# Pairwise products of a recommendation tower: four samples in one 104x104 matmul, or each sample alone at 26x26 in four column groups

## What was changed

Each sample of a quad is multiplied alone: its 26 columns (every fourth of the quad's 104) against its 26 columns. The four samples of a quad write to the PSUM partitions from 0, 32, 64 and 96, which are four column groups of the array. A PSUM bank now holds 8 quads, at 26 floats each, so a chunk has 8 products in place of 16, and the copies to `z` are 122 partitions x 208 floats. A tenth small table is selected on TensorE in place of being gathered, so 17 tables are gathered. The one-hot ring has 5 places in place of 6, and the ids of the selected tables come in two pieces of 5 in place of three of 3; of the first chunk, the second piece is loaded after the last turn. The places of the steps in the order of a chunk follow the new counts.

```diff
-N_SELECTED = 9
+N_SELECTED = 10
-SET_RING = 6
+SET_RING = 5
-IDS_PIECE = 3
+IDS_PIECE = 5
...
+GROUPS = 4
+WIDTH = QUAD // GROUPS
+GROUP_AT = [P // GROUPS * h for h in range(GROUPS)]
+MG = WIDTH * NG1
+Z_ROWS = GROUP_AT[-1] + MG
-BANK_QUADS = 4
+BANK_QUADS = 8
...
-STEPS = SELECTS + [("turn1", 0), ("layer1", 0)] + PRODUCTS[0:4] + [("turn1", 1), ("layer1", 1)] + PRODUCTS[4:6] + [
-         ("turn1", 2), ("layer2", 0), ("turn1", 3), ("layer2", 1), ("turn1", 4)] + PRODUCTS[6:8] + [
-         ("layer3", 0)] + PRODUCTS[8:]
+STEPS = SELECTS + [("turn1", 0), ("layer1", 0)] + PRODUCTS[0:2] + [("turn1", 1), ("layer1", 1)] + PRODUCTS[2:3] + [
+         ("turn1", 2), ("layer2", 0), ("turn1", 3), ("layer2", 1), ("turn1", 4)] + PRODUCTS[3:4] + [
+         ("layer3", 0)] + PRODUCTS[4:]
...
-ONE_HOT_AFTER = {0: [0, 1, 2], 3: [3, 4], 5: [5]}
+ONE_HOT_AFTER = {0: [0, 1, 2], 1: [3, 4]}
...
-            eng.dma_start(to[s].rearrange("(f g) u -> f g u", g=NG1), of[s:MS:QUAD, s]).then_inc(done, 16)
+            eng.dma_start(to[s].rearrange("(f g) u -> f g u", g=NG1), rows_of(of, s)).then_inc(done, 16)
...
                 for u in range(BANK_QUADS):
                     four = feats[:, n * BANK_QUADS + u, :, :].rearrange("p f s -> p (f s)")
-                    out = ps_g[0:MS, n % G_RING, u * QUAD * NG1:(u + 1) * QUAD * NG1]
-                    mm = pe.matmul(out, four[:, 0:MS], four[:, QUAD:QUAD + MS], start=True, stop=True)
+                    for h, at in enumerate(GROUP_AT):
+                        mm = pe.matmul(ps_g[at:at + MG, n % G_RING, u * MG:(u + 1) * MG], four[:, h:MS:GROUPS],
+                                       four[:, QUAD + h:QUAD + MS:GROUPS], start=True, stop=True)
...
-            src = ps_g[0:MS, n % G_RING, 0:BANK_QUADS * QUAD * NG1].rearrange(
-                "p (u g s) -> p s g u", u=BANK_QUADS, s=QUAD)
-            copy(to[0:MS, :, :, u0:u0 + BANK_QUADS], src).then_inc(done, 1)
+            src = ps_g[0:Z_ROWS, n % G_RING, 0:BANK_QUADS * MG].rearrange(
+                "p (u g w) -> p w g u", u=BANK_QUADS, w=WIDTH)
+            copy(to[0:Z_ROWS, :, :, u0:u0 + BANK_QUADS], src).then_inc(done, 1)
...
-                        if more and i % IDS_PIECE == IDS_PIECE - 1:
+                        if more and i % IDS_PIECE == IDS_PIECE - 1 and not (is_first(k) and i == N_SELECTED - 1):
                             load_ids_rep(k + 1, i // IDS_PIECE)
...
+                        if is_first(k) and i == NT - 1:
+                            load_ids_rep(k + 1, N_SELECTED // IDS_PIECE - 1)
```

More of the change, by code:

```diff
@@ L108 @@
            ("select", 4), ("turn0", 3), ("select", 5), ("turn0", 4), ("select", 6), ("turn1", 0), ("select", 7),
-           ("turn1", 1), ("select", 8), ("turn1", 2)] + PRODUCTS[0:4] + [("turn1", 3)] + PRODUCTS[4:8] + [
-           ("turn1", 4)] + PRODUCTS[8:]
+           ("turn1", 1), ("select", 8), ("turn1", 2), ("select", 9)] + PRODUCTS[0:2] + [("turn1", 3)] + PRODUCTS[2:4] + [
+           ("turn1", 4)] + PRODUCTS[4:]
 SELECTS = [("select", 0), ("select", 1), ("turn0", 0), ("select", 2), ("turn0", 1), ("select", 3), ("turn0", 2),
-           ("select", 4), ("turn0", 3), ("select", 5), ("turn0", 4), ("select", 6), ("select", 7), ("select", 8)]
-STEPS = SELECTS + [("turn1", 0), ("layer1", 0)] + PRODUCTS[0:4] + [("turn1", 1), ("layer1", 1)] + PRODUCTS[4:6] + [
-         ("turn1", 2), ("layer2", 0), ("turn1", 3), ("layer2", 1), ("turn1", 4)] + PRODUCTS[6:8] + [
-         ("layer3", 0)] + PRODUCTS[8:]
+           ("select", 4), ("turn0", 3), ("select", 5), ("turn0", 4), ("select", 6), ("select", 7), ("select", 8),
+           ("select", 9)]
+STEPS = SELECTS + [("turn1", 0), ("layer1", 0)] + PRODUCTS[0:2] + [("turn1", 1), ("layer1", 1)] + PRODUCTS[2:3] + [
+         ("turn1", 2), ("layer2", 0), ("turn1", 3), ("layer2", 1), ("turn1", 4)] + PRODUCTS[3:4] + [
+         ("layer3", 0)] + PRODUCTS[4:]
 STEPS_LAST = STEPS + [("last1", 0), ("last2", 0), ("last3", 0), ("last1", 1), ("last2", 1), ("last3", 1)]
@@ L171, in dlrm_program @@
         z_at = nc.sbuf_base
-        z = sb("z", [P, QUAD * NG1 * NQ])
+        z_area = sb("z_area", [P, max(MG * NQ, 2304)])
+        z = nc.alloc_sbuf_tensor_at("z", [P, MG * NQ], F32, offset=z_at)
         pick = nc.alloc_sbuf_tensor_at("pick", [N_SELECTED, N_SELECTED, P], F32R, offset=z_at)
[L174 to L178, removed]
+        ids_first = nc.alloc_sbuf_tensor_at("ids_first", [N_SELECTED, CHUNK], I32, offset=z_at + 5120)
+        ids_first_r = nc.alloc_sbuf_tensor_at("ids_first_r", [N_SELECTED, CHUNK], F32R, offset=z_at + 6144)
+        ids_wide = nc.alloc_sbuf_tensor_at("ids_wide", [N_SELECTED * CHUNKS, CHUNK], I32, offset=z_at + 7168)
+        ids_narrow = nc.alloc_sbuf_tensor_at("ids_narrow", [N_SELECTED * CHUNKS, CHUNK], I16, offset=z_at + 8192)
+        assert 4 * N_SELECTED * P <= 5120 and N_SELECTED * CHUNKS <= P
         packed = sb("packed", [P, KC, CHUNK])
@@ L202, in dlrm_program, with rows_of @@
                   for j in range(TILES)]
-        z_whole = z[:].rearrange("p (s g u) -> p s g u", s=QUAD, g=NG1)
-        z_half = [z[:, j * QUAD * NG1 * NQ_TILE:][:, 0:QUAD * NG1 * NQ_TILE].rearrange(
-            "p (s g u) -> p s g u", s=QUAD, g=NG1) for j in range(TILES)]
+        z_whole = z[:].rearrange("p (w g u) -> p w g u", w=WIDTH, g=NG1)
+        z_half = [z[:, j * MG * NQ_TILE:(j + 1) * MG * NQ_TILE].rearrange(
+            "p (w g u) -> p w g u", w=WIDTH, g=NG1) for j in range(TILES)]
+        def rows_of(of, s):
+            first = GROUP_AT[s % GROUPS] + s // GROUPS
+            return of[first:GROUP_AT[s % GROUPS] + MG:WIDTH, s // GROUPS]
         ps_ids = [ps_g[:, n, :] for n in range(G_RING)] + [ps_m[:].rearrange("p n s -> p (n s)"),
@@ L277, in store_z @@
         def store_z(eng, to, of, s, done):
-            eng.dma_start(to[s].rearrange("(f g) u -> f g u", g=NG1), of[s:MS:QUAD, s]).then_inc(done, 16)
+            eng.dma_start(to[s].rearrange("(f g) u -> f g u", g=NG1), rows_of(of, s)).then_inc(done, 16)
         def store_last(eng, j, s, done):
-            eng.dma_start(z_last[j][:, s].rearrange("(f g) u -> f g u", g=NG1), z_half[j][s:MS:QUAD, s]
+            eng.dma_start(z_last[j][:, s].rearrange("(f g) u -> f g u", g=NG1), rows_of(z_half[j], s)
                           ).then_inc(done, 16)
```

## The computation

```python
e = jnp.stack([tbl_0[ids[:, 0]], tbl_1[ids[:, 1]], ..., tbl_26[ids[:, 26]]], axis=1)   # 2048 x 27 x 128, fp32
z = jnp.einsum('bfd,bgd->bfg', e, e)[:, _TRIL_I, _TRIL_J]                              # strictly lower triangle
h = jnp.concatenate([z.reshape(2048, -1), dense_ctx], axis=1)                          # 367 columns
h = jnp.maximum(h @ W_top1 + b_top1, 0.0)                                              # 512
h = jnp.maximum(h @ W_top2 + b_top2, 0.0)                                              # 256
y = h @ W_top3
```

## The kernel as it stood

| what | value |
|---|---|
| time, median of 3 runs (lowest to highest) | 395.48 us (394.83 to 395.52) |
| the profiled execution: its own time | 395.5 us |
| its span in the trace | 393.3 us |
| mean granted TensorE clock | 0.983 |
| TensorE matmul busy | 363.4 us (92%), 2993 instructions |
| TensorE weight load busy | 350.8 us (89%) |
| VectorE busy | 238.8 us (61%) |
| ScalarE busy | 145.5 us (37%) |
| GpSimd busy | 279.4 us (71%) |
| DMA | 38.31 MB, mean 97 GB/s |

### Profiler output for the unedited kernel

One profiled execution on the slowest core, in us unless ns is written; L12 is line 12 of the kernel. 1 busy time (PEld: TensorE's weight loads), 2 busy tenths in 40 slices (PEclk: granted clock), 3 DMA queues, 4 the chain that ended last, 5 costly groups with the idle time before them and its releaser, 6 DMA issues.

```text
span 393.3 us, 8315 instructions
## 1 busy us (share of the span) xinstructions
PE 363.4 (92%) x2993; PEld 350.8 (89%) x2993; DVE 238.8 (61%) x266; ACT 145.5 (37%) x353; POOL 279.4 (71%) x311
## 2 busy tenths in 40 slices
PE   2959879999999999899998999899999999999966
PEld 2858769999999999899998999899998999999965
DVE  5998746954499337944499335954389345931312
ACT  6777323433332433333332333324332332424300
POOL 6777777777777777777777777777777777777130
PEclk9988989999999999999999999999999999999989
DMA  8997223432144323432144223432144323322230
GB/s 200 256 224 203 73 64 104 122 98 63 51 136 115 73 55 120 102 93 60 53 130 123 73 55 100 117 88 71 53 129 112 86 52 83 112 74 55 42 59 16
DMA packets 37378, 38.31 MB, mean 97 GB/s; under 512 B 21010, under 2 KB 30412, under 8 KB 37364
## 3 DMA queue, kind: packets, MB, share of 16 engines
q0 software_dynamic: 9568, 19.31, 18.6%
q1 hardware_dynamic: 18227, 14.28, 14.1%
q10 hardware_dynamic: 9569, 4.53, 5.4%
HBM read 32.51 MB, written 5.58 MB: 97 GB/s over the span
## 4 chain that ended last, share of the span: by engine, by line
POOL 47%; PE 28%; issue 17%; DMA 6%; POOLq 1%; DVE 1%; ACT 0%; ACTq 0%
POOL gathered L406 46%; PE ps_g L474 7%; PE ps_s L446 5%; PE ps_s L444 5%; PE ps_m L486 3%; DMA gathered<-tbl_dram,ids_now 2%; PE ps_t L456 2%; PE ps_m L494 2%; DMA gathered<-tbl_dram,ids_all 2%; PE ps_t L524 1%; PE ps_s L541 1%; DMA z_last<-z 1%; PE ps_g L524 1%; DMA packed_last<-z_last 1%; DMA ids_all<-ids_gathered_dram 0%
## 5 line engine op out<-in xcount | busy, mean ns | idle before, releaser
L406 POOL DMA_INDIRECT gathered<-tbl_dram,ids_now x252 | 238.3, 946 | 76.8 <-issue 75.6
L752 DVE TENSOR_TENSOR one_hot<-ids_rep,ps_r 125x1280 fp32r<-125x1280 int16 (+1 forms) x144 | 178.4, 1301 | 5.2 <-PE ps_s L446 5.1
L444 PE MATMUL ps_s<-one_hot,table_hi 125*128 125x256 f32 x624 | 156.2, 290 | 6.1 <-DVE table_lo L827 4.8
L446 PE MATMUL ps_s<-one_hot,table_lo 125*128 125x256 f32 x624 | 151.6, 283 | 0.0
L444 PEld LDWEIGHTS ps_s<-one_hot,table_hi 125*128 125x128 f32 x624 | 120.3, 193 | 7.0 <-issue 6.6
L446 PEld LDWEIGHTS ps_s<-one_hot,table_lo 125*128 125x128 f32 x624 | 120.4, 193 | 0.0
L474 PE MATMUL ps_g<-feats 128*104 128x104 f32 x1024 | 101.0, 258 | 0.6 <-ACT feats L607 0.5
L474 PEld LDWEIGHTS ps_g<-feats 128*104 128x104 f32 x1024 | 99.1, 174 | 2.1 <-ACT feats L607 0.7
L602 DVE COPY z<-ps_g 104x416 f32<-104x416 f32 x64 | 37.9, 592 | 103.8 <-PE ps_g L474 103.8
L607 ACT ACTIVATE feats<-ps_s 128x256 f32<-128x256 f32 x72 | 27.6, 383 | 102.4 <-PE ps_s L446 102.4
L607 ACT ACTIVATE feats<-ps_t 128x512 f32<-128x512 f32 (+1 forms) x80 | 44.3, 554 | 46.1 <-PE ps_t L456 39.6
(11 more groups left out here) (52 smaller groups left out, 97.9 us busy)
## 6 DMA issues: line engine op xcount, KB each, us to landing
z_dram<-z SPq DMA_DIRECT2D x28, 169.0 KB
ids_rep<-ids ACTq DMA_DIRECT2D x21, 192.0 KB, 4.9
gathered<-tbl_dram,ids_now POOLq DMA_INDIRECT x252, 2.5
table_raw<-tbl_dram SPq DMA_DIRECT2D x6, 448.0 KB
table_raw<-tbl_dram SPq DMA_DIRECT2D x3, 560.0 KB
packed<-z_dram SPq DMA_DIRECT2D x56, 29.2 KB
packed<-z_dram SPq DMA_DIRECT2D x28, 22.8 KB
gathered<-tbl_dram,ids_all POOLq DMA_INDIRECT x36, 7.1
```

Source lines behind the costliest of these rows:

```text
L406: pool.indirect_dma_start(gathered[:, j, s, :], None, tables[GATHERED[s]], bass.IndirectOffsetOnAxis(ids[:, s:s + 1], 0),).then_inc(rows_g ...
L444: pe.matmul(ps_s[:, i % 2, 0:CHUNK], table_hi[:, rows, :], picks, start=(first + b == 0), stop=False)
L446: mm = pe.matmul(ps_s[:, i % 2, 0:CHUNK], table_lo[:, rows, :], picks, start=False, stop=(first + b == BLOCKS[i] - 1))
L752: dve.tensor_tensor(one_hot[:, at % SET_RING, 0:n * CHUNK].rearrange("p (b s) -> p b s", b=n), ids_rep[0:RP, i, :].unsqueeze(1).broadcast_ ...
```

## Expected

GpSimd's gathers (45.0 us a chunk) and TensorE (45.00 us busy) were taken to bind together. From 395.5 us, 20 us of gathers and about 2 us more were taken off, giving 374 us, range 368 to 404 us.

## Timing with the edit

Change in run time: +0.91%.

The changed kernel takes 399.33 us, the median of 5 runs (398.09 to 401.46), against 395.31 us (394.83 to 395.52) of the kernel before beside it: a ratio of 1.0091, 95% interval 1.006 to 1.0122. It is slower by 0.9%; 374 us was forecast.

The account below looks back on a forecast made before the run.

Parts of the forecast that it names:

- the gathers: On GpSimd, two gathers fewer per chunk: 42.5 us in place of 45.0, 20 us less over the run.
- TensorE's other work: TensorE per chunk without the new products: 45.0 + 2.3 (selects) - 0.2 (transposes) - 12.2 (old products) = 34.9 us.
- the old products: TensorE's products before the change: 128 instructions a chunk at 0.095 us, 12.2 us, which fall away.
- a pair of select matmuls: Selecting the tenth table on TensorE: ten more blocks a chunk, a pair every 0.23 us, 2.3 us added.
- the price of the products: 512 small TensorE instructions a chunk, 25 ns each alone; 6.3 us if two of four column groups overlap, limit 7.6 us.
- a chunk of the loop taken for all chunks: Whole run: GpSimd's 2.5 us saved per chunk counted as 20 us, with TensorE at 41.2 us a chunk staying below 42.5.
- the tenth table at the start: At the start, loading and splitting one more table should fit into waits for gathers.
- the tail: Behind the last gather: some 3 us of products leave it; the sum takes off about 2 us besides the gathers' 20.
- The way to the slower side that was named: Small matmuls one after another at 25 ns: products 12.8 us, TensorE 47.7 us a chunk, 417 us; slower had chance 0.27.

## Review

### Why the prediction was wrong

**Main cause.** Cutting each sample into a 26x26 multiply of its own makes 512 TensorE instructions a chunk, each with a weight load, where there were 128. Where the program meets them for the first time, in the first chunk above all, TensorE executes them faster than its instruction stream is delivered, and stands still: four gaps, 7.4 us, in the products of the first chunk, 10.5 us of such gaps in the whole run. They lie about 256 instructions apart, and in the loop, whose instructions are there after its first pass, they are absent. Behind the longest gap the granted clock fell to half for some 3 us. Leaving out half of these instructions in the first chunk alone brought the time from 399.3 to 388.1 us; keeping all of them and taking away 25 of the 26 columns that each streams left it at 398.3 us. With two samples per multiply at 52x52 in two column groups, 256 instructions a chunk, the gaps in the products vanished and the whole change took 377.7 us.

**Right: the gathers.** A table less to gather was to save 16 gathers of 1.25 us, 20 us. The last gather started 20.0 us earlier (342.8 in place of 362.8 us). The end did not follow, since TensorE was late.

**Right in sum: TensorE's other work.** 34.9 us a chunk beside the products were forecast. A window of one chunk in the loop shows 43.25 us busy, which less 8.4 us of products leaves 34.9:

```profile
194.54:238.06 43.52, 43.25 (x776) 40.92 (x771) 27.38 (x27) 13.08 (x38) 32.85 (x36) 1.00 0.35 91
```

That is luck in part, as errors in it cancel. TensorE was busy for 43.6 us in a chunk before, not for 45.0: the window that the forecast took holds 385 instructions, a chunk in the loop 370 (45.44 us long, 43.45 busy, and 44.78, 43.72, in the windows of two chunks; the difference is mostly waits for gathers). Against this, the old products cost 11.7 us and not 12.2 (32 in 2.93 us, start to start), and a pair of select matmuls now comes every 0.240 us in place of 0.235, 0.4 us for 88 pairs. Why, and where the remaining half microsecond comes from, was not tried.

**The first step that failed: the price of the products.** The forecast scaled a weight load down to 25 ns an instruction and let two column groups overlap, which made 6.3 us a chunk, under the 7.6 us that the pace of the gathers leaves. The instructions come faster than one per 25 ns, but one still costs 16.4 ns in place of the assumed 12.3, 8.4 us a chunk. So TensorE took 43.5 us and the gathers, with 42.5, did not set the pace. A chunk became 0.85 us shorter and not 2.5, which over the six chunks between the first and the last layer 3 is 9.9 us of the miss. With two groups the products cost 6.7 us, below the limit, and six chunks from layer 3 to layer 3 took 255.5 us, 42.6 each.

**The second: a chunk of the loop taken for all chunks.** The sum took eight times what one chunk in the loop would save. In the loop the instructions are there already; the first chunk, the loop's first pass and the last chunk have to get each one first. The forecast had no term for this. The start (up to the first layer 3) became 5.9 us longer than in the kernel before, where it should have become shorter. Measured against the kernel with two groups, this is the larger of the two steps: the start is 12.0 us longer with four groups, the six chunks are 6.8 us longer.

**Not as said: the tenth table at the start.** That it is loaded and split was to fit into waits for gathers. The first product of the first chunk begins at 48.77 us, where it was 45.62 us; with the same small products and nine tables selected it begins at 43.68 us. There TensorE then waits 4.1 us for a gather, so how much of this reached the end is not shown.

**Wrong: the tail.** It was to lose 2 to 3 us and became 2.8 us longer. In the last chunk's final products there is one more gap, of 1.31 us, then a wait of 2.92 us for the packed products (2.01 before), and then the granted clock is low for a window of 10.5 us:

```profile
376.90:387.40 10.50, 9.33 (x40) 8.60 (x40) 1.13 (x4) 0.00 (x0) 1.70 (x3) 0.51 0.29 51
```

In the kernel before, the clock in that stretch was 0.81 on average (376 to 385 us). The gap is not all of it: with two groups and without a gap, the tail was 26.6 us, still 1.1 us longer than before, with a wait of 5.4 us for the packed products. So products that end earlier are met by a longer wait there. How much is due to the gap, the wait and the clock, no run separates.

**The way to the slower side that was named** was another one: the small matmuls one after another at 25 ns, for 417 us. In the loop that did not happen. The time came out slower through the start and the tail, at a loss of a few us, where the loop gained. That 399.3 us lies in the stated range of 368 to 404 us is due to the width of the range, not to a way that had been worked out.

### What to carry to other kernels

When one matmul is cut into many small ones, count the instructions, weight loads included, and ask how fast they can reach the engine where the code is run for the first time: here the loop hid it after its first pass, the chunks unrolled ahead of the loop and behind it did not. A half-way cut (two samples, two groups) had half of the instructions, cheaper products in sum, and turned a loss of 0.9% into a gain of 4.3%. And when a change moves the bound from one engine to another, compare the new work with the other engine's pace to the microsecond: here 7.6 us were free, 8.4 were used. Take that pace over a whole chunk, with the window cut at the same instruction on both ends.

### What the runs showed of the hardware

- Column groups overlap even in fp32: a 104-column instruction takes 92 ns before (32 in 2.93 us), a pair of 52 columns in two groups takes 52 ns, and four of 26 columns, one in each group, take about 66 ns in the loop (16.4 each). The sum per chunk is smaller with two groups, 6.7 against 8.4 us.
- The rate with four groups does not hang on the granted clock: in the first chunk 121 instructions took 1.89 us while the clock was 0.50 (windows from 53.5 to 55.0 us) and 119 took 1.83 us at 1.00 (57.5 to 58.5 us), where a select took 0.21 us at 0.50 and 0.12 us at 1.00. What sets the rate was not tried.
- Straight through new code, the supply of instructions is slow against such matmuls: the third and fourth gap in the first chunk end at 60.51 and 65.89 us, 5.4 us for 256 instructions that take 2.1 us to run. Where selects of 0.12 us run, 256 instructions last some 15 us (128 matmuls of 0.12 us), and among the selects of the changed kernel no such gap is seen (0.7 us at most, behind a turn).
- The number of moving columns hardly counts at this size: 128 instructions with one moving column took 1.89 us, 128 with 26 columns 2.07 us.
